# Gaussian attention on two 64-row halves of the array, in phases over eight banks

## The edit

Each tile of 128 rows becomes two blocks of 64, one on partitions 0 to 63 and one on 64 to 127. A group g is half of the heads of one chunk. In a phase, the lower half works on one head and the upper half on another, their matmuls issued in turn into two banks; in a later phase the halves swap heads and add to the same banks. Groups alternate between banks 4 to 7 and 0 to 3. A phase that adds waits for the end of the phase that opened its banks; a group waits for the copies of the group two before. All projections follow all of attention, in banks 4 to 7, and the feed-forward exchanges its two sets of banks. The loads of the first feed-forward weights are released by the end of attention and by eight projection groups.

```diff
+HEADS = [((0, 4), (1, 5)), ((2, 6), (3, 7))]
+BANK_OF = {0: 0, 4: 1, 1: 2, 5: 3, 2: 0, 6: 1, 3: 2, 7: 3}
...
-            g.wait_ge(s_amm, 24)
+            g.wait_ge(s_t0, 32)
+            g.wait_ge(s_t1, 32)
             load_w1(0)
-            g.wait_ge(s_amm, 32)
+            g.wait_ge(s_omm, 8)
             load_w2(0)
...
+            def half_products(g, half, h, first, last):
+                c, k, r = g // 2, h % 4, REACH[h % 4]
+                bank = pb[(4, 0)[g % 2] + BANK_OF[h]]
+                blocks = [j for j in range(max(8 * c - 2, 0), 8 * c + 10)
+                          if j % 2 == half and 64 * j + 64 + r > 512 * c and 64 * j - r < 512 * c + 512]
+                for j in blocks:
+                    t, left, p = j // 2, 64 * j - r, 64 * half
+                    lo, hi = max(512 * c, left), min(512 * c + 512, left + 64 + 2 * r)
+                    off = POFF[k] + lo - (128 * t - r)
+                    yield pe.matmul(
+                        bank[:, lo - 512 * c:hi - 512 * c],
+                        vt[p:p + 64, t * 1024 + h * 128:t * 1024 + (h + 1) * 128],
+                        prob[p:p + 64, off:off + hi - lo],
+                        start=(first and j == blocks[0]), stop=(last and j == blocks[-1]),
+                        skip_group_check=True)
+
+            def phase(g, h0, h1, first):
+                a, b = half_products(g, 0, h0, first, not first), half_products(g, 1, h1, first, not first)
+                mm0 = mm1 = None
+                for x, y in zip_longest(a, b):
+                    mm0, mm1 = x or mm0, y or mm1
+                mm0.then_inc(s_t0, 1)
+                mm1.then_inc(s_t1, 1)
+
+            def attend(g):
+                c = g // 2
+                if g % 2 == 0:
+                    pe.wait_ge(s_vev, groups_of(4 * c + 4))
+                if g == 0:
                     pe.wait_ge(s_prob, 4)
...
+                if g == 1:
+                    pe.wait_ge(s_vev, len(VORDER))
+                (p, q), (u, w) = HEADS[g % 2]
+                if g >= 2:
+                    pe.wait_ge(s_ata, 2 * (g - 2) + 1)
+                    pe.wait_ge(s_atd, 2 * (g - 2) + 1)
+                phase(g, p, q, True)
+                if g >= 2:
+                    pe.wait_ge(s_ata, 2 * (g - 2) + 2)
+                    pe.wait_ge(s_atd, 2 * (g - 2) + 2)
+                phase(g, u, w, True)
+                pe.wait_ge(s_t0, 4 * g + 1)
+                pe.wait_ge(s_t1, 4 * g + 1)
+                phase(g, q, p, False)
+                pe.wait_ge(s_t0, 4 * g + 2)
+                pe.wait_ge(s_t1, 4 * g + 2)
+                phase(g, w, u, False)
 
             def project(c):
-                pe.wait_ge(s_ata, 4 * (c + 1))
-                pe.wait_ge(s_atd, 4 * (c + 1))
+                pe.wait_ge(s_ata, max(4 * (c + 1), 14))
+                pe.wait_ge(s_atd, max(4 * (c + 1), 14))
...
-            attend(0)
-            attend(1)
-            attend(2)
-            project(0)
-            attend(3)
-            project(1)
-            project(2)
-            project(3)
+            for g in range(8):
+                attend(g)
+            for c in range(4):
+                project(c)
...
+            def att_second(g):
+                for i, (_, h) in enumerate(HEADS[g % 2]):
+                    v.wait_ge(s_t0, 4 * g + 3 + i)
+                    col = h * OWN + (g // 2) * 512
+                    v.tensor_copy(att[:, col:col + 512],
+                                  pb[(4, 0)[g % 2] + BANK_OF[h]][:, :]).then_inc(s_atd, 1)
...
+            def att_first(g):
+                for i, (h, _) in enumerate(HEADS[g % 2]):
+                    sc.wait_ge(s_t1, 4 * g + 3 + i)
+                    col = h * OWN + (g // 2) * 512
+                    sc.copy(att[:, col:col + 512],
+                            pb[(4, 0)[g % 2] + BANK_OF[h]][:, :]).then_inc(s_ata, 1)
```

More of the change, by code:

```diff
@@ L1 @@
 import math
+from itertools import zip_longest
 import numpy as np
@@ L141, in build_nc @@
     s_vmm, s_vev = sem("s_vmm"), sem("s_vev")
-    s_amm, s_ata, s_atd = sem("s_amm"), sem("s_ata"), sem("s_atd")
+    s_t0, s_t1 = sem("s_t0"), sem("s_t1")
+    s_ata, s_atd = sem("s_ata"), sem("s_atd")
     s_omm, s_xb, s_y = sem("s_omm"), sem("s_xb"), sem("s_y")
@@ L279, in values @@
                 mm.then_inc(s_vmm, 1)
-            def attend(c):
-                pe.wait_ge(s_vev, groups_of(4 * c + 4))
-                if c == 0:
-                    pe.wait_ge(s_prob, 4)
[L285 to L299, removed]
+            def half_products(g, half, h, first, last):
[13 more added lines that the diff above has]
+                        skip_group_check=True)
@@ L312, in project @@
                         mm = pe.matmul(
-                            pb[og % 4][:, :],
+                            pb[4 + og % 4][:, :],
                             att[:, h * OWN + o * 128:h * OWN + (o + 1) * 128],
@@ L331, in widen @@
                         mm = pe.matmul(
-                            pb[4 + g1 % 4][:, :], w1p[p % 2][:, col:col + 128],
+                            pb[g1 % 4][:, :], w1p[p % 2][:, col:col + 128],
                             xn[:, dc * TOK + c * 512:dc * TOK + (c + 1) * 512],
@@ L350, in narrow @@
                         mm = pe.matmul(
-                            pb[g2 % 4][:, 0:n],
+                            pb[4 + g2 % 4][:, 0:n],
                             hid[i % 2][:, b * 512 + tt * 128:b * 512 + (tt + 1) * 128],
@@ L444, in residual @@
                     v.wait_ge(s_omm, og + 1)
-                    v.tensor_tensor(dst, pb[og % 4][:, :], dst, op=ALU.add).then_inc(s_y, 1)
+                    v.tensor_tensor(dst, pb[4 + og % 4][:, :], dst, op=ALU.add).then_inc(s_y, 1)
             v.memset(eps_sb[:, :], float(np.float32(EPS)))
@@ L461, in _ @@
                 normalise(t)
[L462 to L469, removed]
+            for g in range(8):
+                att_second(g)
+            for c in range(4):
+                residual(c)
             for g2 in range(NF2):
@@ L475, in _ @@
                 v.wait_ge(s_f2, g2 + 1)
-                v.tensor_tensor(dst, pb[g2 % 4][:, 0:n], dst, op=ALU.add).then_inc(s_fin, 1)
+                v.tensor_tensor(dst, pb[4 + g2 % 4][:, 0:n], dst, op=ALU.add).then_inc(s_fin, 1)
         @block.scalar
@@ L556, in _ @@
                     kernel_row(t - 10)
-            for c in range(4):
-                att_even(c)
+            for g in range(8):
+                att_first(g)
             sc.wait_ge(s_small, 16)
@@ L563, in _ @@
                 sc.wait_ge(s_f1, g1 + 1)
-                sc.activation(hid[i % 2][:, b * 512:(b + 1) * 512], pb[4 + g1 % 4][:, :], AF.Relu,
+                sc.activation(hid[i % 2][:, b * 512:(b + 1) * 512], pb[g1 % 4][:, :], AF.Relu,
                               bias=small_sb[:, blk:blk + 1]).then_inc(s_relu, 1)
```

## The computation

```python
xn = layernorm(x)                                   # x: 4 x 4096 x 1024
v = xn @ input_weights.T                            # split into 8 heads of 128
probs[h, q, k] = gaussian(k - q - off[h], std[h])   # std 1, 2, 4, 8, 1, 2, 4, 8: depends on h % 4
att = einsum('hqk,bhkd->bhqd', probs, v)
x = x + att @ output_weight.T + relu(xn @ w1 + b1) @ w2 + b2   # w1: 1024 x 4096
```

## The kernel as it stood

| what | us |
|---|---|
| three runs | 594.9, 597.3, 597.89 |
| the profiled execution | 594.79 |
| its span on the slowest core | 593.2 |
| TensorE busy | 583.0 |
| VectorE busy | 163.3 |
| ScalarE busy | 138.7 |

### Profiler output for the unedited kernel

One profiled execution on the slowest core, in us unless ns is written; L12 is line 12 of the kernel. 1 busy time (PEld: TensorE's weight loads), 2 busy tenths in 40 slices (PEclk: granted clock), 3 DMA queues, 4 the chain that ended last, 5 costly groups with the idle time before them and its releaser, 6 DMA issues.

```text
span 593.2 us, 7817 instructions; the slowest of 8 cores (592.5 to 593.2 us)
## 1 busy us (share of the span) xinstructions
PE 583.0 (98%) x3012; PEld 283.2 (48%) x3012; DVE 163.3 (28%) x272; ACT 138.7 (23%) x239; POOL 70.3 (12%) x111
## 2 busy tenths in 40 slices
PE   6899999999999999999999999999999999999998
PEld 5754474544444444444444444444444444444444
DVE  5678044443003021211212030303121221203033
ACT  2565550100330302122120303030212112130300
POOL 8034000796200000000000000000000000000000
PEclk9999999999999999999999999999999999999999
DMA  8995768740592002804500072090000000212034
GB/s 174 253 319 108 93 122 101 117 69 0 73 174 38 0 2 27 101 15 53 90 1 0 1 97 46 2 141 1 2 0 1 0 1 1 90 54 106 36 124 161
DMA packets 26420, 41.42 MB, mean 70 GB/s; under 512 B 9616, under 2 KB 9872, under 8 KB 26384
## 3 DMA queue, kind: packets, MB, share of 16 engines
q0 software_dynamic: 12752, 29.36, 29.1%
q1 hardware_dynamic: 13632, 11.56, 6.6%
HBM read 51.40 MB, written 8.39 MB: 101 GB/s over the span
## 4 chain that ended last, share of the span: by engine, by line
PE 96%; DMA 3%; POOL 1%; issue 0%; DVE 0%; DVEq 0%; POOLq 0%
PE pb L350 37%; PE pb L331 37%; PE pb L312 9%; PE pb L274 9%; DMA win_sb<-wint 3%; PE pb L294 2%; PE pb L258 0%; POOL acc L174 0%; POOL win_sb L177 0%; DVE acc L476 0%; POOL i L183 0%; DVEq L475 0%; POOLq L77 0%
## 5 line engine op out<-in xcount | busy, mean ns | idle before, releaser
L350 PE MATMUL pb<-w2p,hid 128*128 128x512 bf16 (+1 forms) x1032 | 223.5, 377 | 0.0
L331 PE MATMUL pb<-xn,w1p 128*128 128x512 bf16 x1024 | 223.5, 379 | 0.0
L476 DVE TENSOR_TENSOR acc<-pb,acc 128x512 f32<-128x512 f32 x129 | 88.6, 687 | 353.1 <-PE pb L350 353.1
L564 ACT ACTIVATE hid<-pb,small_sb 128x512 bf16<-128x512 f32 x128 | 88.0, 687 | 368.6 <-PE pb L331 368.6
L350 PEld LDWEIGHTS pb<-w2p,hid 128*128 128x128 bf16 x1032 | 101.1, 98 | 120.1
L331 PEld LDWEIGHTS pb<-xn,w1p 128*128 128x128 bf16 x1024 | 100.0, 98 | 121.0
L274 PE MATMUL pb<-win_sb,xn 128*128 128x512 bf16 (+1 forms) x336 | 60.8, 338 | 1.9 <-ACT xn L492 0.9
L312 PE MATMUL pb<-wout_sb,att 128*128 128x512 bf16 x256 | 55.6, 379 | 0.0
L274 PEld LDWEIGHTS pb<-win_sb,xn 128*128 128x128 bf16 x336 | 32.2, 98 | 27.4 <-issue 2.7
L312 PEld LDWEIGHTS pb<-wout_sb,att 128*128 128x128 bf16 x256 | 25.0, 98 | 29.8
L241 POOL TENSOR_TENSOR acc<-acc,b_sb 128x1024 f32<-128x1024 f32 x16 | 37.2, 2348 | 6.1 <-DVE acc L445 6.1
(11 more groups left out here) (40 smaller groups left out, 88.7 us busy)
## 6 DMA issues: line engine op xcount, KB each, us to landing
w1p<-w POOLq DMA_DIRECT2D x4, 2048.0 KB, 25.7
w2p<-w POOLq DMA_DIRECT2D x4, 2048.0 KB, 19.5
out<-acc SPq DMA_DIRECT2D x31, 256.0 KB, 2.0
acc<-xp POOLq DMA_DIRECT2D x15, 512.0 KB, 24.4
win_sb<-wint POOLq DMA_DIRECT2D x4, 512.0 KB, 15.4
wout_sb<-woutt POOLq DMA_DIRECT2D x1, 2048.0 KB, 17.2
acc<-xp SPq DMA_DIRECT2D x1, 512.0 KB, 4.1
xh<-xp POOLq DMA_DIRECT2D x1, 512.0 KB, 31.9
```

The source lines that it names most:

```text
L331: mm = pe.matmul(pb[4 + g1 % 4][:, :], w1p[p % 2][:, col:col + 128], xn[:, dc * TOK + c * 512:dc * TOK + (c + 1) * 512], start=(dc == 0), ...
L350: mm = pe.matmul(pb[g2 % 4][:, 0:n], hid[i % 2][:, b * 512 + tt * 128:b * 512 + (tt + 1) * 128], w2p[p % 2][:, b * 1024 + col:b * 1024 + c ...
L476: v.tensor_tensor(dst, pb[g2 % 4][:, 0:n], dst, op=ALU.add).then_inc(s_fin, 1)
L564: sc.activation(hid[i % 2][:, b * 512:(b + 1) * 512], pb[4 + g1 % 4][:, :], AF.Relu, bias=small_sb[:, blk:blk + 1]).then_inc(s_relu, 1)
```

## Expected

TensorE, busy 98% of the span, was taken as the bound. Attention's 13.8 us would become about 11.3 us before projection, saving about 2.5 us from 597.3 us, with nothing else moving: 594.9 us, range 592.5 to 600.5.

## On the chip

About level: a run takes 0.46% less time than it did.

The changed kernel took 594.01 us (median of 8 runs, 593.44 to 596.05) against 597.27 us of the kernel before (8 runs): ratio 0.9954, 95% interval 0.9938 to 0.997. The medians are 3.3 us apart; the ratio is that of the means, which are 2.7 us apart. A second comparison of the same pair gave 593.82 against 595.22 us: ratio 0.9976, interval 0.9967 to 0.9986. One of the ten runs of the changed kernel in it fell into the chip's slow state (680.37 us, the four cores of one die at clocks of 0.86 to 0.88) and does not enter the ratio. The changed kernel is faster both times; by the ratios 1.4 and 2.7 us bracket what the traces show, 1.6 us.

The account below looks back on a forecast made before the run.

Parts of the forecast that it names:

- the 2.5 us forecast: Attention on TensorE's path: projection starts about 11.3 us after attention begins, against 13.8 us before, saving about 2.5 us.
- The size of attention: Start of attention to first projection on TensorE: about 11.3 us, where attention's two stretches took 13.8 us.
- about 11: TensorE's attention matmuls: 10.2 us by columns with both halves at once, about 11 us with extra for small edges.
- The copies: VectorE copies out of the banks: 11.1 us for 16; fourteen before projection, 10.6 us or more, a limit beside TensorE.
- What was said to stay put: Everything outside attention: output weights land before projection; first expansion weights, 28.2 us, hide in 55 us of projection.
- The rival: Array halves take turns in attention: 20.4 us by columns, some 21 with doubled count, about 604 us; slower by over 0.5%: 0.20.

## Review

### Why the prediction was right, and where its terms were off

The prediction was 594.9 us from 597.3, by a faster attention; measured were 594.01 from 597.27 (0.9954), and in a second comparison 593.82 from 595.22 (0.9976). That the first comparison moved as far as the 2.5 us forecast is in part luck: the traces show 1.6.

**The main cause.** Attention costs TensorE 12.2 us where it cost 13.8, because two 64-row matmuls on different halves of the array stream their columns at the same time. With every block put on the lower half alone, all else equal, attention took 20.33 us and the kernel 601.65. Columns explain the sizes: the whole tiles stream 30,768, 12.8 us at 2.4 GHz, the blocks 45,496, which is 19.0 us one after the other and 9.5 us in perfect pairs. The granted clock is 1.00 in attention of both kernels. The Trainium skill says on its page "TensorEngine Tiling (Array Packing)", section Tiling Modes, that different tiles can execute weight loads and matmuls in parallel; the 20.33 against 12.18 us agree with that.

**Staging gives nothing by itself.** The prediction put no gain on the eight banks and the moved projections. With whole 128-row tiles in the new staging the ratio was 0.9997 (0.9988 to 1.0006), and attention with projection took 68.9 us against 69.03. The chain before had no wait there to remove.

**The size of attention was off by 0.9 us.** The prediction put projection 11.3 us after the start of attention; it came after 12.2, so the saving on the path is 1.6 us and not 2.5. The streaming was not the mistake: the 32 phases, each from its first start to the end of its columns and overlaps counted once, take 10.56 us on the profiled core, where "about 11" was taken. The missing term is the borders between phases: 1.52 us in all, nearly all of it ahead of phases that add, which must wait for the end of the one that opened their banks. The last 0.1 us passes ahead of projection. So a term set too high hid part of one left out. In the first group the opening phases take 180 and 240 ns, TensorE then stands 220 ns, and after the first adding phase 85 ns more. This row of stretches shows that stand (us; busy time and count of PE, PEld, DVE, ACT, POOL; clock, DMA share, GB/s):

```profile
79.71:79.95 0.24, 0.24 (x18) 0.24 (x11) 0.00 (x0) 0.24 (x1) 0.00 (x0) 1.00 0.74 128
79.95:80.15 0.20, 0.15 (x7) 0.04 (x2) 0.00 (x0) 0.20 (x1) 0.00 (x0) 1.00 0.88 143
80.15:80.33 0.18, 0.17 (x9) 0.18 (x9) 0.00 (x0) 0.12 (x1) 0.00 (x0) 1.00 0.96 182
```

In the middle stretch hardly a weight load runs (0.04 of 0.20 us), while PE still looks 0.15 us busy: these are the modelled ends of matmuls already in the array. Idle TensorE time of this kind does not show in the PE column; the weight loads show it.

**The waits themselves are part of it.** TensorE's records of the two waits at that border lie 111 ns apart (418 and 529 ns after attention's first matmul), and the next weight load follows 76 ns behind the second. With one semaphore in place of two, the first stand was 110 ns and attention took 11.25 us on three cores. Three other cores stood once for 0.94 us near the end of attention, and the kernel's time stayed at 0.9971, within the interval of the changed kernel. That one stand lies 582 records of TensorE behind the start of attention, and at the same count, where there is no wait, the changed kernel stands 0.20 or 0.28 us on five of its eight cores: it goes with the place in the program, for a cause not found. So the borders cost what the sum lacked; that fewer waits would shorten the kernel is not shown.

**The copies were no limit.** The prediction set 16 x 0.691 = 11.1 us on VectorE beside TensorE. In the stretch of attention VectorE was busy 9.57 us of 12.20 and ScalarE 8.81, and VectorE's idle time was ended by attention's matmuls:

```profile
79.50:91.70 12.20, 12.09 (x327) 10.84 (x326) 9.57 (x15) 8.81 (x16) 0.00 (x0) 1.00 0.36 81
...
DVE att L478 <- PE pb L300: 20.7, 5, 19.6
```

(The second row is of the waits: total us, times, longest; the longest, 19.6, lies nearly all ahead of attention.) Phases that open banks follow without a stand, so the banks came free in time.

**What was said to stay put did.** Projection took 55.3 us before and after, the feed-forward 442.21 us on every core, and it followed projection with no idle time: the later release of its first weights did no harm.

**The rival.** Halves that take turns were priced at some 21 us of attention and 604 us. Forced onto one half, they took 20.33 us and 601.65: the price was about right, the condition did not occur.

**What stays open.** The first comparison moved by 2.7 us (interval 1.8 to 3.7), the traces by 1.6, the second comparison by 1.4 (0.8 to 2.0). In the first, the kernel before took 597.3 us in most runs, but its traced execution took 594.79; what those 2.5 us were is not seen, as only that execution has a trace. The stand that goes with the place in the program is the other open end: in the trace of the changed kernel attention took 12.46 us on the two cores with 0.28 us of it, 12.07 on the three with 0.20, and 12.18 on the three without.

### What to carry to other kernels

Where a product has a band shorter than its 128-row tile, count columns: halving the rows of a block shrinks what it drags along at its edges, and the two halves of the array run together, so the price is half of the blocks' columns (9.5 us here against 12.8). Here the two wrote to different banks; halves that write to the same bank were not tried. Then add the borders: a phase that must see an earlier one ended cost 0.06 to 0.22 us where the phases were 0.18 to 0.26 us long, and the borders took 1.5 of the 3.3 us to be had. Read such stands from the weight loads and from the starts of matmuls, not from the busy share of PE.

### What the hardware showed that I had not expected

- A matmul on the upper half overtook matmuls of the lower half that stand ahead of it in the program: with five lower blocks issued first, three upper ones started before the fifth lower one (174 ns), and attention took 12.0 to 12.3 us, where it took 12.1 to 12.5 with blocks in turn. The Trainium skill's page "TensorE: Matmul & The Clock Gate" says in Part 3, The mechanism, that matmuls stay in program order and only weight loads are pulled ahead; these starts differ from that, and the measurement decides.
- Going over from 128-row to 64-row matmuls costs about 0.1 us once: the last matmul of the values and the first of attention start 216 ns apart where both are of 128 rows (the kernel before, and the new staging with whole rows) and 311 to 312 ns where attention is of 64. The page "TensorEngine Tiling (Array Packing)" of the Trainium skill, section Tiling Modes, says that a change of the tiling mode drains TensorE; the 0.1 us fits that, though no run here shows a drain as such.
